# Last stage of a fused attention and convolution kernel: who makes the row sums, and how many units ahead

### What does this kernel compute?

```python
# layer 0: group norm, channel attention with 1x1 and 3x3 convolutions, layer norm, residual
x = x + L0(gn(x), ...)
# layer 1: group norm, then a 7x7 convolution, each channel with its own kernel
x_w  = gelu(mean(g) @ w_avg.T + b_avg + max(g) @ w_max.T + b_max)      # g = gn(x), per image and channel
xr   = (x_w[:, :, None] * w_mix[None]).reshape(b, c, 7, 7)
Gx   = sqrt(sum(xr * xr));  Nx = Gx / (mean_over_channels(Gx) + 1e-6)
kern = gamma * (xr * Nx) + beta
out  = x + depthwise_conv(g, kern, padding=3)
```

### What does the change do?

On GpSimd only the pair sums are left. VectorE makes the fours too, and works two units ahead: after the addition of unit k it makes the sums of unit k+2. At the beginning the weights' means are subtracted between the moments of the second and the third group.

```diff
@@ GpSimd, last stage
-                    flat = [t.rearrange("p a x -> p (a x)") for t in (y[:, k], s2[:, s], s4[:, s])]
+                    flat = [t.rearrange("p a x -> p (a x)") for t in (y[:, k], s2[:, s])]
...
                     nc.gpsimd.tensor_tensor(flat[1][:, 0:n - 1], flat[0][:, 0:n - 1], flat[0][:, 1:n], ALU.add).then_inc(pair_ready, 1)
-                    pool.wait_ge(pair_ready, m * UNITS + (k + 1))
-                    pool.sem_inc(passed, 1)
-                    nc.gpsimd.tensor_tensor(flat[2][:, 0:n - 3], flat[1][:, 0:n - 3], flat[1][:, 2:n - 1], ALU.add).then_inc(quad_ready, 1)
@@ VectorE, beginning
+            then(V.memset(gn_st[:], 0.0))
+            def moments(g, at):
+                for q in range(GN_LOADS):
+                    dve.wait_ge(gn_in[q % 2], g * (8 * GN_LOADS) + 16 * (q // 2 + 1))
+                    dve.sem_inc(passed, 1)
+                    for t in range(GN_COLS // 512):
+                        ins = V.bn_stats(gnb[:, at, q * (GN_COLS // 512) + t, :].rearrange("p a s -> p (a s)"),
+                                         gnx[:, q % 2, 512 * t:512 * (t + 1)])
+                    ins.then_inc(gn_used, 1)
+            with dve.Fori(0, G - 1) as g:
+                moments(g, bass.ds(g, 1))
             dve.wait_ge(wmean_ready, 1)
...
             V.tensor_copy(bias_u[:], ps[:, 3, 0:M9]).then_inc(wc_ready, 1)
-            then(V.memset(gn_st[:], 0.0))
-            with dve.Fori(0, G) as g:
-                (the same loads and bn_stats, for all three groups)
+            moments(G - 1, slice(G - 1, G))
@@ VectorE, last stage, box_sums(u, s, k)
+                dve.wait_ge(pair_ready, u + 1)
+                dve.sem_inc(passed, 1)
+                V.tensor_tensor(quad[:, 0:n - 3], pair[:, 0:n - 3], pair[:, 2:n - 1], ALU.add).then_inc(quad_ready, 1)
                 dve.wait_ge(quad_ready, u + 1)
...
@@ VectorE, last stage, after the addition of unit k
-                    if k < UNITS - 1:
-                        box_sums(m * UNITS + (k + 1), 1 - s, k + 1)
+                    if k < UNITS - 2:
+                        box_sums(m * UNITS + (k + 2), s, k + 2)
                     elif not last:
-                        box_sums(m * UNITS + UNITS, 1 - s, 0)
+                        box_sums(m * UNITS + (k + 2), s, k + 2 - UNITS)
             box_weights(0, 0)
-            box_sums(0, 0, 0)
+            for u in range(2):
+                box_sums(u, u, u)
```

### What does the profiler show before the change?

How to read it: one execution, slowest core, us unless ns; L and a number is a source line. 1 busy time by engine, 2 the same in 40 slices (tenths; PEclk the granted TensorE clock), 3 DMA queues, 4 the chain that set the end, 5 groups by cost and what they waited for, 6 DMA issues and landing times.

```text
span 8024.8 us, 176318 instructions
## 1 busy us (share of the span) xinstructions
PE 6880.3 (86%) x61474; PEld 3738.0 (47%) x61474; DVE 6781.2 (85%) x5964; ACT 5217.9 (65%) x8705; POOL 5074.8 (63%) x1851
## 2 busy tenths in 40 slices
PE   4999997979999889899997989999979777878787
PEld 2555554435555444455554444555544344444343
DVE  5999997979999979799998879999978666656565
ACT  2777774448777743687786337777854466666665
POOL 3988892049888800798896018888930366767665
PEclk7999998989999999999998989999989898989899
DMA  5111104921111079111111861111127576777666
GB/s 198 41 48 45 47 37 150 310 88 45 48 45 45 32 230 283 43 48 45 45 47 62 271 208 44 48 45 47 40 92 240 146 163 152 172 160 169 155 155 133
DMA packets 673638, 887.03 MB, mean 111 GB/s; under 512 B 51184, under 2 KB 458736, under 8 KB 655856
## 3 DMA queue, kind: packets, MB, share of 16 engines
q1 hardware_dynamic: 672880, 877.51, 37.1%
HBM read 569.03 MB, written 308.28 MB: 109 GB/s over the span
## 4 chain that ended last, share of the span: by engine, by line
issue 40%; DVE 28%; PE 22%; ACT 4%; POOL 3%; DVEq 1%; DMA 1%; ACTq 1%; SPq 0%; POOLq 0%
DVE ps L1367 13%; PE ps L1250 11%; PE ps L1171 4%; PE ps L1045 3%; DVE arena L1578 2%; DVE arena L1486 2%; DVE arena L1367 2%; DVE arena L1492 2%; DVE arena L1499 2%; DVE arena L1477 2%; DVE arena L1575 1%; PE ps L1058 1%; DVE rstd L1471 1%; ACT arena L964 1%; POOL arena L703 1%
## 5 line engine op out<-in xcount | busy, mean ns | idle before, releaser
L1367 DVE SCALAR_TENSOR_TENSOR ps<-arena,dw,ps 128x1024 f32<-128x1024 f32 (+1 forms) x3136 | 3801.3, 1275 | 195.2 <-ACT ps L781 178.5
L1045 PE MATMUL ps<-arena 128*128 128x512 f32 x6912 | 3162.2, 598 | 80.3 <-ACT arena L770 63.2
L671 POOL TENSOR_TENSOR arena<-arena 128x1024 f32<-128x1024 f32 (+1 forms) x1024 | 2406.0, 2350 | 497.2 <-ACT arena L792 434.4
L1045 PEld LDWEIGHTS ps<-arena 128*128 128x128 f32 x6912 | 1251.8, 192 | 1335.7 <-issue 1216.1
L1250 PE MATMUL ps<-arena 32*26 32x512 f32 x34560 | 1338.8, 650 | 342.8 <-issue 224.3
L1250 PEld LDWEIGHTS ps<-arena 32*26 32x26 f32 x34560 | 709.1, 102 | 972.4 <-issue 769.7
L1171 PE MATMUL ps<-arena 128*128 128x512 f32 x2304 | 1052.0, 603 | 5.5 <-ACT arena L903 5.5
L770 ACT ACTIVATE arena<-ps,bias_u 128x512 f32<-128x512 f32 x1152 | 782.7, 680 | 342.2 <-PE ps L1045 341.4
L792 ACT ACTIVATE arena<-arena,dw 128x1024 f32<-128x1024 f32 (+1 forms) x768 | 873.0, 1137 | 159.5 <-POOL arena L671 159.1
L703 POOL TENSOR_TENSOR arena<-arena 128x2143 f32<-128x2143 f32 x120 | 566.1, 4718 | 559.6 <-ACT arena L964 554.8
L643 POOL TENSOR_TENSOR var<-sqm,mu 128x128 f32<-128x128 f32 x64 | 29.3, 458 | 1403.3 <-ACT mu L742 1403.3
(11 more groups left out here) (142 smaller groups left out, 7373.6 us busy)
## 6 DMA issues: line engine op xcount, KB each, us to landing
arena<-in_x SPq DMA_DIRECT2D x224, 768.0 KB, 5.7
arena<-x_scratch SPq DMA_DIRECT2D x480, 256.0 KB, 4.9
arena<-in_x SPq DMA_DIRECT2D x64, 1536.0 KB, 6.4
arena<-v_scratch SPq DMA_DIRECT2D x128, 768.0 KB, 6.5
x_scratch<-arena SPq DMA_DIRECT2D x384, 256.0 KB, 3.2
v_scratch<-arena SPq DMA_DIRECT2D x180, 512.0 KB, 2.6
out<-arena SPq DMA_DIRECT2D x1536, 52.0 KB
arena<-in_toep SPq DMA_DIRECT2D x96, 364.0 KB, 6.2
```

The source lines that it names most:

```text
L671: nc.gpsimd.tensor_tensor(acc, acc, part, ALU.add).then_inc(pool_step, 1)
L1045: ins = mm(ps[:, 4 + t % 2, :], wc[:, k, P * m:P * (m + 1)], xin[:, odd, k, TILE * j:TILE * (j + 1)], start=(k == 0), stop=(k == G - 1))
L1367: V.scalar_tensor_tensor(out=dst if last else acc, in0=ubuf[:, m, r0 + dy:r1 + dy, dx:dx + W], scalar=dw[:, m, 3 * dy + dx:3 * dy + dx + 1 ...
```

### What were the times without the change?

| what | value |
|---|---|
| time, median of 3 runs | 8000.72 us (7979.16 to 8022.54) |
| the profiled execution | 8026.6 us, span 8024.8 us |
| TensorE busy, whole span | 6880.3 us (86%) |
| VectorE busy | 6781.2 us (85%) |
| ScalarE busy | 5217.9 us (65%) |
| GpSimd busy | 5074.8 us (63%) |
| 6900 to 7200 us, in the last stage: TensorE, VectorE, ScalarE, GpSimd busy | 240.45, 187.68, 194.88, 208.48 of 300 us |
| the same stretch: granted TensorE clock, DMA share | 0.90, 0.72 |

### What happened to the run time?

Faster: a run takes 1.2% less time than it did.

| kernel | median, us | ratio to the kernel before, 95% interval |
|---|---|---|
| before, six runs | 8026.56 (7979.16 to 8036.96) | |
| after, six runs | 7934.24 (7928.16 to 7948.0) | 0.9879 (0.985 to 0.9909) |

The change takes 1.2% off, some 92 us by the medians. Three of the six runs of before are those of the first table, whose median was 8000.72 us. The forecast of 7944 us was 10 us off in the time; as a difference it was too small, 57 us against about 92.

What follows compares the result with a forecast made beforehand. The prediction took TensorE to set the pace in the last stage. From 8000.7 us it took off 40 us there and 17 us at the beginning, giving 7944 us, range 7880 to 8015 us.

Steps and rivals of the forecast that it cites:

- TensorE sets the pace and 101.3 us of its idle time could be won: Last stage: of TensorE's 342.8 us idle, 101.3 us ends with VectorE's last sum; 40 us taken as won.
- TensorE's "issue" gaps: Last stage: 224.3 us of TensorE's idle time, which the change was said not to touch.
- GpSimd and VectorE keep each other out: Last stage: the seventh sum took 5.71 us against its sister's 2.39 us, with a GpSimd sum then under way.
- The gain comes from moving 3.76 us off GpSimd; the order of two units ahead is only a cost: Last stage: 3.76 us on GpSimd becomes about 2.4 us on VectorE; chain 1.4 us shorter, up to 3.3 us more.
- The additions and stores slip and take back 60 of the 101 us: Last stage: additions and stores slip some 4 us a unit; new TensorE and ScalarE waits leave 40 of 101 us won.
- The beginning, where the moments of x now start before the weights' means are subtracted, 17 us: Kernel's beginning: moments start near 22 us instead of 40.62 us, subtraction mostly fits into load waits; gives 17 us.
- The way to the other side, 8080 us: Last stage: later additions cost TensorE about 0.8 us a unit, 100 us less the 17; chance of slower 0.16.

### Why was the prediction right, and where it was not?

**The main cause.** The change makes the kernel 1.2% faster (ratio 0.9879, 0.985 to 0.9909) because VectorE's and GpSimd's sums in the last stage hardly run at the same time any more, and TensorE waits less for what VectorE makes (45.5 us in place of 101.3 us). Before, whichever started second stood still, and TensorE waited for the result. It takes both halves of the edit. With the fours moved to VectorE but no lead of two units, the kernel took 8240.5 us (ratio 1.0255). With the lead but the fours on GpSimd it took 7996.7 us (0.9948). With both it took 7934.2 us. That collisions make the difference without the lead was shown by cutting GpSimd's pair sums from 2143 to 32 columns in the kernel with the fours moved and no lead: 8240.5 us became 7912.9 us, with VectorE's program unchanged. For the kernel before, which was not run without its collisions, the link is read from the traces. An end to the collisions is not all that is needed: with the lead but the fours on GpSimd, VectorE's sums were stretched by only 54 us, and TensorE still waited 103.8 us, for additions that stood behind VectorE's 716.6 us of waits for GpSimd's fours.

The lead works through its order; this and what follows in this paragraph is read from the traces. VectorE asks for the pairs of unit k+2 as soon as it has added unit k, mostly finds them not ready, waits for GpSimd (107 times in 120, 395.1 us in all), and sums while GpSimd has nothing to do. The next pair falls beside VectorE's addition, which has one operand in PSUM and kept its 2.28 us beside a pair of 3.76 us, or beside VectorE's next wait. Moving the fours leaves GpSimd short enough for that pattern.

**TensorE sets the pace and 101.3 us of its idle time could be won: right.** Its waits for VectorE fell to 45.5 us, so 55.8 us of them were won where the prediction took 40. The wait for VectorE's last sum went from 101.3 us to 4.0 us; the rest is the new wait for additions. That the change leaves TensorE's "issue" gaps alone did not hold: they grew from 224.3 to 247.2 us.

**GpSimd and VectorE keep each other out: right, read from one sum of 5.71 us where 2.39 us is the undisturbed length.** A pair sum of GpSimd was under way when that sum started. The sums of before were stretched by 186 us on VectorE (759.2 us against 240 x 2.39) and 207 us on GpSimd (1109.7 us against 240 x 3.76); after the change by 6 us and 29 us. The Trainium skill, "SBUF — State Buffer", section "Who interferes with whom", says that a VectorE instruction with both inputs in SBUF contends with a GpSimd instruction that reads SBUF, that the shared port pair is an exclusive lock, and that VectorE with at most one SBUF input, outside its 2-port modes, doesn't contend. The traces agree: 5.71 us in place of 2.39 us for a sum, 2.27 to 2.29 us throughout for the addition with its operand in PSUM.

**The gain comes from moving 3.76 us off GpSimd; the order of two units ahead is only a cost: this step failed.** The prediction took the move as the whole gain and the lead as what stood against it. The move alone, without the lead, lost 2.6%: VectorE's sums were stretched by 363 us, and TensorE waited 290.3 us for them. The lead is what turns the move into a gain, since it puts the pairs and the sums one behind the other in time. That the sum still gave a time only 10 us off is in part luck: it took the gain from the wrong half of the edit, and it started from a median 26 us below that of all six runs, which made up for most of the 35 us that the forecast gain fell short.

**The additions and stores slip and take back 60 of the 101 us: mis-sized.** The slip is real. Five additions in a row began 7.2, 6.1, 5.5, 6.0 and 1.2 us after ScalarE had scaled the unit, where before an addition started as soon as ScalarE or TensorE was done; the prediction had some 4 us. ScalarE got 126.4 us of waits for stores. But with half as many stores, and those waits gone, the time fell by only 17 us, and the intervals of the two ratios overlap. TensorE's waits for the additions cost 41.5 us. The last stage gained 69.9 us in the traces where 40 were forecast. Part of the surplus is that TensorE's matmuls themselves took 34.1 us less: the mean fell from 650 to 641 ns. No run took this part apart.

**The beginning, where the moments of x now start before the weights' means are subtracted, 17 us: right in size.** TensorE's first q, k, v matmul came 16.6 us earlier. The two starts that the estimate was made from were both some 3 to 4 us late. Before, the moments start at 37.63 us, and 40.62 us is a later piece of them; with the new beginning they start at 18.38 us (18.06 us with the new beginning alone), where 22 us was estimated. By the times alone this part isn't shown: ratio 0.9984 (0.9961 to 1.0008).

**The way to the other side, 8080 us, from TensorE waiting 0.8 us more a unit for later additions,** did not come. TensorE waited for additions 39 times, at most 2.7 us at a time, and over the 120 units its waits for VectorE fell by 0.5 us a unit.

Open stays why TensorE's "issue" gaps differ (224.3 us before, 247.2 us after, 176.7 us in the slowest kernel, with the fours moved and no lead). No run took them apart. Open too are the 9.8 us between the beginning and the last stage; two profiled runs of the same last stage differed by 13.6 us.

### What carries over to other kernels?

When an operation's mean is well above its shortest duration, look in the timeline for the engine it meets. Count that stretch before moving work between the two: three sums on VectorE cost 7.2 us a unit alone and 10.2 us beside GpSimd's pairs. A lead of one more unit can be worth more than the slack it gives, because it sets which engine waits for which, and with that whether they overlap at all. And a new wait in the table, here 126 us, is worth testing before it is called a loss: with these gone, the time fell by 17 us.

### What did the runs show of the hardware?

- GpSimd's and VectorE's tensor sums on SBUF keep each other out for about the length of the other's sum. A 2.39 us sum took up to 5.94 us in the kernel before, a 3.76 us sum up to 5.89 us.
- SyncE's time to issue 16 stores followed their number, not their bytes: 9.6 us with 52 KB each, 9.3 us with 26 KB each, 4.6 us for 8 stores of 52 KB (means; one unit in five stores 48 KB or 24 KB).
- TensorE's granted clock was lowest in the kernel whose TensorE waited most. Columns: the stretch, its length, busy time of PE, PEld, DVE, ACT and POOL with counts, granted clock, DMA share, GB/s; first the slowest kernel (fours moved, no lead), then the same with the pairs cut.

```profile
6600.00:7200.00 600.00, 448.58 (x10824) 230.59 (x10827) 479.17 (x159) 338.72 (x854) 177.84 (x39) 0.84 0.62 139
```

```profile
6600.00:7200.00 600.00, 493.25 (x13175) 255.56 (x13151) 432.22 (x194) 406.93 (x1022) 59.83 (x46) 0.94 0.74 169
```

The clock was 0.84 against 0.94 of full speed, a mean over stretches at 1.2 and at 2.4 GHz. From 7200 to 7800 us it was 0.84 against 0.90. The same 34560 matmuls took 1435.9 and 1308.2 us, so about 128 of the 325 us between the two profiled runs came as longer matmul time and not as waits. The Trainium skill, "TensorE: Matmul & The Clock Gate", section "Part 1: The HAM clock gate (the "warmup" mystery)", says that the throttled state is the default and that activity releases it; the two rows agree.
